# A graph network layer on one core: pass 1's constant row moved into the weights, its turned tiles kept, and the split repeated in passes 2 and 3

## The chip, the cores and the metric

The kernel runs on one core of a Trainium2 chip. The metric is device time in microseconds (us). The engines are TensorE (PE: matmuls and transposes), VectorE (DVE), ScalarE (ACT), GpSimd (POOL) and SyncE (SP, which only issues transfers). Each engine runs its own program in order, and the engines meet at semaphores.

## The reference

One layer for 50,000 nodes of 256 features and 25,000 weighted edges: a normalisation, two graph convolutions over its result, linear attention with a gate beside them, and a last sub-layer on the normalised sum.

```python
def _gcn_conv(x, W, b, src, dst, ew, n_nodes):
    ...
    norm = dinv[src2] * ew2 * dinv[dst2]
    xw = x @ W
    msg = xw[src2] * norm[:, None]
    out = jax.ops.segment_sum(msg, dst2, num_segments=n_nodes)
    return out + b
...
def _L0_mix_ref(x, Wqkv, Wproj, bproj, ln_g, ln_b, Wg1, bg1, Wg2, bg2):
    ...
    k = jax.nn.softmax(k, axis=1)
    context = jnp.einsum('bnhd,bnhv->bhdv', k, v)
    out = jnp.einsum('bnhd,bhdv->bnhv', q, context).reshape(b, n, c)
    ...
    xn = (x - mu) * jax.lax.rsqrt(var + 1e-05) * ln_g + ln_b
    hgate = jax.nn.gelu(xn @ Wg1 + bg1, approximate=False)
    gate = jax.nn.sigmoid(hgate @ Wg2 + bg2)
    return out * gate @ Wproj + bproj
...
xn = _layernorm(x, axis=-1)
x = x + _L0_gnn_ref(xn, edge_index, edge_weight, ...) + _L0_mix_ref(xn[None], ...)[0]
x = x + _L0_ffn_ref(_layernorm(x, axis=-1)[None], L0_ffn_weight, L0_ffn_bias)[0]
```

## The kernel before

The nodes stand in 98 tiles of 512, each as 128 partitions of 4 rows of 256. After a setup (weights, degrees; names `i_`) four passes go over all tiles: pass 1 (names `g_`) normalises x, turns each tile by TensorE transposes into features by nodes, and multiplies it with the merged weights `wpq`; pass 2 (`k_`) loads x again, normalises and turns it again, and forms keys, their exponentials and the attention's sums, and the edge messages of the first convolution; pass 3 (`m_`) takes the turned tiles that pass 2 stored and forms the gate, the attention's output, the projection and the messages of the second convolution; pass 4 (`f_`) is the last sub-layer. Every pass is one function `step(a)` for each engine, walked over the tiles; `a.t` is the tile, `a.ahead(k)` the tile k later, and the order of calls in `step` is the order of that engine's work. Tiles have rings of 2 (`a.b`) or 4 (`a.u`) buffers.

A product of fp32 accuracy is made of three matmuls of a shorter type: each operand is split into a rounded part ("hi", written by a copy) and the remainder ("lo", written by a subtraction), and hi·hi, hi·lo and lo·hi are added in PSUM (`product`). In passes 1 and 2 ScalarE writes `xTh` from the PSUM tile `pT` that the transposes fill (`first_parts`), and VectorE subtracts it from `pT` into `xTl` (`rest`). The normalised tile times the weights lacks a constant row, which a further small matmul per row block adds in pass 1 (`s_parts`, L725). In pass 1 POOL takes the powers of the variances (`tile_roots`, L582). In pass 2 SP stores `xTh` and `xTl` to DRAM, and in pass 3 SP loads them, so that pass 3 has no split of its own:

```python
def step(a):
    pe.wait_ge(xT_in[a.u], 64 * (a.i + 1))
    ...
    product(te, pH[:, :], whole(wg1g_s), whole(parts), True, True).then_inc(h_p, 1)
    ...
    edge_sums(a)
    projection(a.ahead(-1), 0)
    pe.wait_ge(hid_lo, a.t + 1)
```

In pass 3 VectorE scales the hidden layer (`scale_hidden`), ScalarE applies its function, VectorE writes its low half (`rest_of_hidden`, L1297), TensorE forms the gate (`pGt`), ScalarE its tanh (L1454), VectorE multiplies it in (`gated`, L1303) and splits the product (`rest_of_gated`, L1307); `join` adds the projection to the first convolution.

## Time and profile before

| | |
|---|---|
| median of three runs | 3415.76 us (3410.22 to 3417.28) |
| the profiled execution | 3416.07 us, span 3414.3 us |
| TensorE busy in the span | 3203.7 us (94%) |
| VectorE, ScalarE, POOL busy | 2698.1, 2144.2, 2075.2 us |

| stretch, us from the span's start | length | PE | DVE | ACT | POOL | DMA share |
|---|---|---|---|---|---|---|
| setup, 0 to 186 | 186 | 142.86 | 159.30 | 2.79 | 5.97 | 0.08 |
| pass 1, 186 to 893 | 707 | 685.56 | 523.86 | 475.14 | 423.49 | 0.62 |
| pass 2, 893 to 1765 | 872 | 858.67 | 697.17 | 692.95 | 591.22 | 1.01 |
| pass 3, 1765 to 2770 | 1005 | 932.41 | 741.35 | 501.29 | 596.12 | 0.97 |
| pass 4, 2770 to 3414 | 644 | 584.25 | 576.42 | 472.06 | 458.40 | 0.70 |

The columns of the second table are busy us of each engine in that stretch, and the mean busy share of the core's 16 DMA engines. A pass's length divided by 98 is about the time of a tile.

### The profile page before, as it was taken

To read this page: it belongs to the slowest core of one execution; us is meant where nothing else is said; L and a number is where in the kernel's file an instruction comes from. 1 tells how busy PE (TensorE), PEld (TensorE's weight loads), DVE (VectorE), ACT (ScalarE), POOL (GpSimd) and SP (SyncE) were. 2 spreads that over 40 slices of the span, in tenths; PEclk is the share of its full clock that TensorE was granted. 3 is DMA by queue.
4 is the path that set the end of the run, shared out by engine and by line. 5 is a ranking of instruction groups with operands and counts; after the bars stand their busy time and mean duration, and the time that the engine had idled before them with its cause. 6 is when DMAs were issued, how large, how long until landed. Compare 5 with 4: busy or idle time off the path is not lost. (4 is left out here: it accounts for less than half of the span.)

```text
span 3414.3 us, 68947 instructions
## 1 busy us (share of the span) xinstructions
PE 3203.7 (94%) x17506; PEld 2717.1 (80%) x17506; DVE 2698.1 (79%) x7635; ACT 2144.2 (63%) x4025; POOL 2075.2 (61%) x2383
## 2 busy tenths in 40 slices
PE   7879999999799999999989999999999969999998
PEld 4558888888688888888878888888888857777777
DVE  8967777777588888888857777777777769999997
ACT  0047777666588888888855555555555547777776
POOL 0046666666566676666645656666665647777776
PEclk9989999999899999999999999999999989999999
DMA  1046666666699999999979999999999957777775
GB/s 45 4 159 231 225 233 230 226 224 229 235 318 318 314 314 320 316 317 314 316 232 322 305 306 309 303 308 305 305 310 304 294 189 245 250 246 250 248 248 183
DMA packets 326632, 883.45 MB, mean 259 GB/s; under 512 B 47676, under 2 KB 125309, under 8 KB 326583
## 3 DMA queue, kind: packets, MB, share of 16 engines
q1 hardware_dynamic: 245047, 778.35, 65.9%
q0 software_dynamic: 81536, 104.53, 15.0%
q8 instruction: 20, 0.33, 0.0%
q14 instruction: 29, 0.24, 0.0%
HBM read 467.86 MB, written 414.85 MB: 259 GB/s over the span
## 5 line engine op out<-in xcount | busy, mean ns | idle before, releaser
L1224 POOL DMA_INDIRECT agg_d<-m_comb,m_rowi x196 | 330.9, 1688 | 324.7 <-ACT m_comb L1441 118.4
L877 POOL DMA_INDIRECT h_d<-k_comb,k_rowi x196 | 339.6, 1733 | 220.6 <-ACT k_comb L1105 177.9
L1526 POOL TENSOR_TENSOR f_x2b<-f_x,ffnb_row 128x256 f32<-128x256 f32 x392 | 357.2, 940 | 134.6 <-issue 72.1
L1624 PE MATMUL f_pA<-wabsT,f_absx 128*128 128x256 f32 x1568 | 370.9, 379 | 0.0
L582 POOL TENSOR_TENSOR g_roots<-g_ve,minus_half 128x8 f32<-128x8 f32 x98 | 164.1, 1675 | 322.6 <-DVE g_ve L657 313.1
L1008 PE MATMUL k_pG<-k_xn,k_en 128*128 128x256 f32 x1568 | 354.8, 379 | 1.4 <-ACT k_en L1099 1.4
L1624 PEld LDWEIGHTS f_pA<-wabsT,f_absx 128*128 128x128 f32 x1568 | 298.0, 190 | 41.9
L1008 PEld LDWEIGHTS k_pG<-k_xn,k_en 128*128 128x128 f32 x1568 | 290.3, 190 | 37.1 <-ACT k_en L1099 1.6
L763 ACT ACTIVATE g_qs<-g_pPQ,g_dv 128x256 f32<-128x256 f32 x392 | 185.6, 473 | 211.6 <-PE g_pPQ L725 153.2
L204 PE MATMUL g_pPQ<-wpq_hi,g_xTh 128*128 128x512 f32 x784 | 317.3, 405 | 0.0
L204 PE MATMUL g_pPQ<-wpq_lo,g_xTh 128*128 128x512 f32 x784 | 311.1, 397 | 0.0
L204 PE MATMUL g_pPQ<-wpq_hi,g_xTl 128*128 128x512 f32 x784 | 309.7, 395 | 0.0
L686 DVE SCALAR_TENSOR_TENSOR g_h<-g_qs,g_dv,g_pPQ 128x256 f32<-128x256 f32 x392 | 182.4, 479 | 126.6 <-ACT g_qs L763 125.8
L745 ACT ACTIVATE g_xn<-g_xt,g_roots 128x256 f32<-128x256 f32 x392 | 232.4, 594 | 38.7 <-DVE g_r L670 38.7
L858 POOL DMA_INDIRECT k_xg<-q_d,k_info x196 | 217.9, 1112 | 59.6 <-issue 59.3
L1212 POOL DMA_INDIRECT m_xg<-h_d,m_info x196 | 210.2, 1073 | 60.0 <-issue 60.0
L616 POOL DMA_INDIRECT g_dvd<-dinv_d,g_info x196 | 195.0, 995 | 66.6 <-issue 64.2
L204 PE MATMUL m_pZ<-wproj_hi,m_yTl 128*128 128x256 f32 x784 | 221.3, 282 | 0.0
L204 PE MATMUL m_pZ<-wproj_lo,m_yTh 128*128 128x256 f32 x784 | 220.5, 281 | 0.0
L1056 ACT ACTIVATE k_xn<-k_xt,k_roots 128x256 f32<-128x256 f32 x392 | 212.6, 596 | 11.8 <-DMA k_drow<-drow_d 11.8
L204 PE MATMUL m_pZ<-wproj_hi,m_yTh 128*128 128x256 f32 x784 | 220.0, 281 | 0.0
L1641 ACT ACTIVATE f_xf<-f_x,f_nmr,f_rstd 128x256 f32<-128x256 f32 x392 | 203.2, 600 | 22.5 <-DVE f_nmr L1571 22.5
(271 smaller groups left out, 9575.5 us busy)
## 6 DMA issues: line engine op xcount, KB each, us to landing
h_d<-g_h SPq DMA_DIRECT2D x98, 528.0 KB
m_h<-h_d SPq DMA_DIRECT2D x98, 528.0 KB, 4.8
g_xt<-in_x SPq DMA_DIRECT2D x98, 512.0 KB, 5.3
q_d<-g_qs SPq DMA_DIRECT2D x98, 512.0 KB
...
```

Of the source, the lines that this page charges most:

```text
L204: last = te.matmul(result, left(k, l), right(k, r), start=start and k == 0 and n == 0, stop=stop and k == 1 and n == len(PASSES) - 1)
L616: pool.indirect_dma_start(dvd[a.u][:, c:c + 1], None, dinv_d[:, :], where).then_inc(dvd_in, 16)
L745: done = a_.activation(xn[a.b][:, r, :], xt[a.u][:, r, :], ACT.Identity, bias=roots[a.u][:, 2 * ROWS + r:2 * ROWS + r + 1], scale=roots[a. ...
L858: pool.indirect_dma_start(xg[a.u][:, c, :], None, q_d[:, :], where).then_inc(g_in[a.u], 16)
L877: pool.indirect_dma_start(h1_d[:, :], where, comb[a.b][:, c, :], None, compute_op=ALU.add).then_inc(scattered, 16)
L1008: last = te.matmul(pG[:, c, :], en[a.b][:, r, c * P:(c + 1) * P], xn[a.u][:, r, :], start=r == 0, stop=r == ROWS - 1)
L1056: last = a_.activation(xn[a.u][:, r, :], xt[a.u][:, r, :], ACT.Identity, bias=roots[a.u][:, 2 * ROWS + r:2 * ROWS + r + 1], scale=roots[a. ...
L1212: pool.indirect_dma_start(xg[a.u][:, c, :], None, h1_d[:, :], where).then_inc(g_in[a.u], 16)
L1224: pool.indirect_dma_start(agg2_d[:, :], where, comb[a.b][:, c, :], None, compute_op=ALU.add).then_inc(scattered, 16)
L1526: last = pool.tensor_tensor(x2b[a.b][:, r, :], x2[a.u][:, r, :], ffnb_row[:, :], ALU.add)
L1624: last = te.matmul(halves(pA)[:, r, :], absx[a.b][:, k, r * P:(r + 1) * P], wabsT[:, k, :], start=False, stop=r % 2 == 1 and k == 1)
L1641: last = a_.activation(xf[a.b][:, r, :], x2[a.u][:, r, :], ACT.Identity, bias=nmr[a.u][:, r:r + 1], scale=rstd[a.u][:, r:r + 1])
```

## The change

Pass 1. The weights' rows have their last row subtracted in the setup (six more loads that repeat one row over the partitions), and the constant row takes the place of the last weight row. The last column of the normed tile is a one, written once by POOL; so `s_parts` and its matmuls are gone. ScalarE copies the turned tile out of PSUM as it is (`xTf`, a ring of 4); SP stores it to DRAM (`xT_d`, 512 KB per tile), and VectorE makes both parts from it.

Pass 2. Normalisation and transposes are gone. SP loads x and the turned tile; ScalarE makes `xTh` and VectorE `xTl`. The sums of exponentials use raw x, with the scale of each row put into ScalarE's copy of the exponentials (`take_exps`); ScalarE and VectorE form `base` from raw x, two rows each. `xTh` and `xTl` are no longer stored; VectorE writes the row numbers of the scatter into `info_all`.

Pass 3. SP loads the turned tile (512 KB, before 2 of 512 KB); ScalarE and VectorE make both parts a third time, and TensorE's step begins with a wait for VectorE's part. The count of equal rows (`rowf`) is gone; POOL copies the row numbers instead. A few operations ahead of the pass are new (`gmean`).

```diff
@@ setup, VectorE
-                v.tensor_tensor(wpq[:, :, 0:D], w1[:, :, :], w2[:, :, :], ALU.add)
                 for c in range(2):
-                    v.tensor_scalar(wg1g[:, c, :], wg1[:, c, :], lngc[:, c:c + 1], None, ALU.mult)
+                    v.tensor_tensor(w1[:, c, :], w1[:, c, :], w1_last[:, :], ALU.subtract)
+                    v.tensor_tensor(wpq[:, c, 0:D], w2[:, c, :], w2_last[:, :], ALU.subtract)
+                    v.tensor_tensor(wqkv[:, c, 0:2 * D], wqkv[:, c, 0:2 * D], wqk_last[:, :], ALU.subtract)
...
+                v.scalar_tensor_tensor(wpq[:, 1, 0:D], s_row[:, :], ident[:, P - 1:P], wpq[:, 1, 0:D], ALU.mult, ALU.add).then_inc(split_r, 1)
@@ pass 1, SP, POOL, VectorE, TensorE, ScalarE
+                    sp.wait_ge(xT_r, 2 * (a.t + 1))
+                    sp.dma_start(of_tile(xT_d, a.t), xTf[a.u][:, :, :].rearrange("p c n -> p (c n)")).then_inc(xT_out[a.u], 16)
...
                 for b in range(2):
+                    pool.memset(xn[b][:, :, D - 1:D], 1.0)
                     last = pool.memset(h1[b][:, :, :], 0.0)
                 last.then_inc(zeroed, 1)
...
-                    for c in range(2):
-                        dve.wait_ge(hi_r, 2 * a.t + c + 1)
-                        last = v.tensor_tensor(xTl[a.b][:, c, :], pT[:, c, :], xTh[a.b][:, c, :].bitcast(f32), ALU.subtract)
-                    last.then_inc(lo_r, 1)
+                    dve.wait_ge(xT_r, 2 * (a.t + 1))
+                    after(dve, pq_p, ROWS * (a.t - 1))
+                    v.tensor_copy(xTh[a.b][:, :, :], xTf[a.u][:, :, :]).then_inc(hi_r, 1)
+                    dve.wait_ge(hi_r, a.t + 1)
+                    v.tensor_tensor(xTl[a.b][:, :, :], xTf[a.u][:, :, :], xTh[a.b][:, :, :].bitcast(f32), ALU.subtract).then_inc(lo_r, 1)
...
-                        product(te, pPQ[:, r, :], rows_of(parts, r), whole(wpq_s), True, False)
-                        te.matmul(pPQ[:, r, 0:D], ones[:, :], s_parts[:, 0, :], start=False, stop=True).then_inc(pq_p, 1)
-
+                        product(te, pPQ[:, r, :], rows_of(parts, r), whole(wpq_s), True, True).then_inc(pq_p, 1)
+
+                pe.wait_ge(zeroed, 1)
                 transposes(At(0, 0))
...
-                        a_.activation(xTh[a.b][:, c, :], pT[:, c, :], ACT.Copy).then_inc(hi_r, 1)
+                        a_.activation(xTf[a.u][:, c, :], pT[:, c, :], ACT.Copy).then_inc(xT_r, 1)
@@ pass 2, VectorE, TensorE, ScalarE
-                    v.scalar_tensor_tensor(xb[a.b][:, :, :], xn[a.u][:, :, :], KEEP * KEEP, xt[a.u][:, :, :], ALU.mult, ALU.add).then_inc(xb_r, 1)
+                    for r in DVE_ROWS:
+                        last = v.tensor_scalar(xb[a.b][:, r, :], xt[a.u][:, r, :], roots[a.u][:, ROWS + r:ROWS + r + 1],
+                                               roots[a.u][:, 2 * ROWS + r:2 * ROWS + r + 1], ALU.mult, ALU.add)
...
                     keys(a)
-                    transposes(a.ahead(1))
                     exp_sums(a.ahead(-1))
...
-                    for r in range(0, ROWS, 2):
-                        scale = tailmask[:, 0:1] if a.fixed() and a.t == TILES - 1 else 1.0
-                        last = a_.activation(en[a.b][:, r:r + 2, :], pE[:, r // 2, :].rearrange("p (r n) -> p r n", r=2), ACT.Copy, scale=scale)
+                    for r in range(ROWS):
+                        factor = last_rstd if a.fixed() and a.t == TILES - 1 else roots[a.u]
+                        last = a_.activation(en[a.b][:, r, :], pE[:, r // 2, (r % 2) * D:(r % 2 + 1) * D], ACT.Copy, scale=factor[:, r:r + 1])
@@ pass 3, VectorE, TensorE, ScalarE
+                def rest(a):
+                    if not a.live():
+                        return
+                    dve.wait_ge(hi_r, a.t + 1)
+                    v.tensor_tensor(xTl[a.b][:, :, :], xTf[a.u][:, :, :], xTh[a.b][:, :, :].bitcast(f32), ALU.subtract).then_inc(lo_r, 1)
+
...
                     gated(a)
+                    rest(a.ahead(1))
                     rest_of_gated(a)
...
-                    pe.wait_ge(xT_in[a.u], 64 * (a.i + 1))
+                    pe.wait_ge(lo_r, a.t + 1)
                     after(pe, hpre_r, a.t)
...
                     take_sums(a)
+                    first_parts(a.ahead(1))
                     act.wait_ge(gate_p, a.t + 1)
```

VectorE's program in pass 1, a tile's end and the next one's beginning. Before (`g_xTl` is the low part, `g_h` the first convolution's rows, `g_roots` and `g_ve` the tile's roots):

```order
L677 TENSOR_TENSOR g_xTl<-g_pT,g_xTh 128x512 [waits hi_r] x2
L684 COPY g_h<-g_dv 128x4 [waits dv_r]
L686 SCALAR_TENSOR_TENSOR g_h<-g_qs,g_dv,g_pPQ 128x256 [waits q_r] x3
L666 SCALAR_TENSOR_TENSOR g_roots<-g_mv,g_roots 128x4 [waits root_r]
L667 TENSOR_TENSOR g_ve<-g_ve,g_roots 128x4
L670 TENSOR_TENSOR g_r<-g_ve,g_roots 128x4 [waits nmr_steps]
```

and now:

```order
L705 CAST g_xTh<-g_xTf 128x1024 [waits pq_p,xT_r]
L707 TENSOR_TENSOR g_xTl<-g_xTf,g_xTh 128x1024 [waits hi_r]
L713 COPY g_h<-g_dv 128x4 [waits dv_r]
L715 SCALAR_TENSOR_TENSOR g_h<-g_qs,g_dv,g_pPQ 128x256 [waits q_r] x3
L694 SCALAR_TENSOR_TENSOR g_roots<-g_mv,g_roots 128x4 [waits root_r]
L695 TENSOR_TENSOR g_ve<-g_ve,g_roots 128x4
L698 TENSOR_TENSOR g_r<-g_ve,g_roots 128x4 [waits nmr_steps]
```

The rounding now stands ahead of the subtraction on VectorE, and the rest follows as it did.

TensorE's program in pass 2, from the end of the keys (`k_pK`) of a tile to the next tile's keys. Before:

```order
L198 MATMUL k_pT<-ident,k_xn 128x128 [waits k_lo_r,k_xn_r]
L1008 MATMUL k_pG<-k_xn,k_en 128x256 [waits en_r]
L1019 MATMUL k_pC<-k_msg_hi,k_same 128x256 [waits k_comb_r,k_mlo_r,k_same_r]
...
L1028 MATMUL k_pE<-ident,k_eT 128x128 [waits en_r,e_r]
...
L204 MATMUL k_pK<-k_xTh,wk_hi 128x512 [waits e_r,k_lo_r]
```

and now:

```order
L207 MATMUL k_pK<-k_xTh,wk_lo 128x512
L1044 MATMUL k_pG<-k_xt,k_en 128x256 [waits en_r]
L1055 MATMUL k_pC<-k_msg_hi,k_same 128x256 [waits k_comb_r,k_mlo_r,k_same_r]
...
L1064 MATMUL k_pE<-ident,k_eT 128x128 [waits en_r,e_r]
...
L207 MATMUL k_pK<-k_xTh,wk_hi 128x512 [waits e_r,k_lo_r]
```

The sums of exponentials now follow the keys at once.

VectorE's program in pass 3, from the hidden layer's low half (`m_hid_s`) to the next tile's coefficients (`m_c`). Before:

```order
L1297 TENSOR_TENSOR m_hid_s<-m_hid,m_hid_s 64x512 [waits hid_hi]
L1284 SCALAR_TENSOR_TENSOR m_msg_lo<-m_xg,m_c,m_msg_hi 128x256 [waits m_mhi_r]
...
L1318 SCALAR_TENSOR_TENSOR m_zb<-m_h,m_dd,m_pZ 128x256 [waits z_p]
...
L1303 SCALAR_TENSOR_TENSOR m_yT<-m_gT,m_pO 128x1024 [waits ylo_r,gate_r,o_p]
L1307 TENSOR_TENSOR m_yTl<-m_yT,m_yTh 128x1024 [waits yhi_r]
L1256 TENSOR_TENSOR m_c<-m_info,m_xg 128x2 [waits m_info_r]
```

and now:

```order
L1326 TENSOR_TENSOR m_hid_s<-m_hid,m_hid_s 64x512 [waits hid_hi]
L1307 SCALAR_TENSOR_TENSOR m_msg_lo<-m_xg,m_c,m_msg_hi 128x256 [waits m_mhi_r]
...
L1347 SCALAR_TENSOR_TENSOR m_zb<-m_h,m_dd,m_pZ 128x256 [waits z_p]
...
L1332 SCALAR_TENSOR_TENSOR m_yT<-m_gT,m_pO 128x1024 [waits ylo_r,gate_r,o_p]
L1315 TENSOR_TENSOR m_xTl<-m_xTf,m_xTh 128x1024 [waits m_hi_r]
L1336 TENSOR_TENSOR m_yTl<-m_yT,m_yTh 128x1024 [waits yhi_r]
L1289 TENSOR_TENSOR m_c<-m_info,m_xg 128x2 [waits m_info_r]
```

The next tile's low part `m_xTl` stands behind `m_yT`, and the first matmul of TensorE's step in this pass has the wait `m_lo_r` in place of that for the load.

## Rows read from the trace of the kernel before

**Rows 1.** Stretches of passes 1 to 3: length, busy us by engine, PEclk, DMA share, GB/s.

```profile
400.00:600.00 200.00, 200.00 (x1042) 168.95 (x1041) 152.49 (x579) 141.54 (x290) 122.91 (x199) 1.00 0.66 230
1200.00:1400.00 200.00, 200.00 (x1149) 177.08 (x1148) 162.94 (x483) 161.63 (x367) 138.44 (x138) 1.00 1.03 317
2200.00:2400.00 200.00, 189.55 (x1094) 163.84 (x1093) 150.62 (x382) 103.28 (x162) 122.62 (x121) 1.00 1.00 307
```

**Rows 2.** Timeline of TensorE in pass 1: start, us, instruction.

```profile
231.27 1.03 PE L198 MATMUL g_pT<-ident,g_xn 128*128 128x128 f32 x8
...
238.08 0.28 PE L725 MATMUL g_pPQ<-s_parts,ones 128*128 128x256 f32 x1
238.20 1.03 PE L198 MATMUL g_pT<-ident,g_xn 128*128 128x128 f32 x8
```

**Rows 3.** Timeline of VectorE and POOL in pass 1, one tile.

```profile
407.79 1.29 DVE L677 TENSOR_TENSOR g_xTl<-g_pT,g_xTh 128x512 fp32r<-128x512 f32 x2
409.00 0.16 DVE L684 COPY g_h<-g_dv 128x4 f32<-128x4 f32 x1
...
410.56 0.48 DVE L686 SCALAR_TENSOR_TENSOR g_h<-g_qs,g_dv,g_pPQ 128x256 f32<-128x256 f32 x1 [0.62 <-ACT g_qs L763]
...
412.07 0.48 DVE L686 SCALAR_TENSOR_TENSOR g_h<-g_qs,g_dv,g_pPQ 128x256 f32<-128x256 f32 x1 [0.58 <-ACT g_qs L763]
...
408.16 1.68 POOL L582 TENSOR_TENSOR g_roots<-g_ve,minus_half 128x8 f32<-128x8 f32 x1 [2.11 <-DVE g_ve L657]
```

**Rows 4.** Groups of VectorE's instructions in the setup: busy us, mean ns.

```profile
L450 DVE TENSOR_TENSOR wpq_lo<-i_wpq,wpq_hi 128x1024 fp32r<-128x1024 f32 x1 | 1.2, 1226 | 0.0
...
L446 DVE CAST wpq_hi<-i_wpq 128x1024 fp32r<-128x1024 f32 x1 | 0.7, 685 | 0.0
```

**Rows 5.** Timeline of TensorE in pass 2.

```profile
1301.83 1.03 PE L198 MATMUL k_pT<-ident,k_xn 128*128 128x128 f32 x8
1302.70 3.62 PE L1008 MATMUL k_pG<-k_xn,k_en 128*128 128x256 f32 x16
```

**Rows 6.** Timeline of TensorE in pass 3, one tile.

```profile
2300.35 0.39 PE L204 MATMUL m_pH<-m_xTh,wg1g_hi 128*128 128x512 f32 x1
...
2306.78 0.28 PE L204 MATMUL m_pZ<-wproj_hi,m_yTl 128*128 128x256 f32 x1
2307.59 0.50 PE L1397 MATMUL m_pGt<-m_hid_s,wg2s_hi 128*128 128x512 f32 x1 [0.53 <-DVE m_hid_s L1297]
...
2310.27 0.39 PE L204 MATMUL m_pH<-m_xTh,wg1g_hi 128*128 128x512 f32 x1
```

**Rows 7.** Timeline of ScalarE and VectorE in pass 3, the same tile.

```profile
2308.82 1.27 ACT L1454 ACTIVATE m_gT<-m_pGt,bg2c 128x512 f32<-128x512 f32 x2 [1.29 <-PE m_pGt L1398]
...
2310.18 1.22 DVE L1303 SCALAR_TENSOR_TENSOR m_yT<-m_gT,m_pO 128x1024 f32<-128x1024 f32 x1 [0.95 <-issue]
```

**Rows 8.** Pass 4's power; lines L1517 and L684: min/median/max ns.

```profile
2782.06 1.22 DVE L1549 TENSOR_TENSOR f_x<-f_zbt,f_a2t 128x1024 f32<-128x1024 f32 x1
...
2782.33 1.81 POOL L1517 TENSOR_TENSOR f_rstd<-f_ve,minus_half 128x4 f32<-128x4 f32 x1 [2.53 <-DVE f_ve L1565]
...
L1517 POOL TENSOR_TENSOR f_rstd<-f_ve,minus_half x98: 1007/1017/1848, 2778.0 to 3386.7; 128x4 f32<-128x4 f32 x98
...
L684 DVE COPY g_h<-g_dv x98: 152/163/186, 204.2 to 880.6; 128x4 f32<-128x4 f32 x98
```

**Rows 9.** A stretch early in pass 2, columns as in rows 1.

```profile
912.00:914.00 2.00, 0.00 (x0) 0.00 (x0) 1.27 (x3) 1.99 (x7) 0.00 (x0) 1.00 0.45 167
```

**Rows 10.** Timeline of TensorE and POOL at the start of pass 1.

```profile
196.30 1.97 PE L198 MATMUL g_pT<-ident,g_xn 128*128 128x128 f32 x8 [22.78 <-ACT g_xn L745]
...
198.65 1.89 POOL L631 MEMSET g_h<- 128x1056 f32 x2
...
203.53 0.63 PE L204 MATMUL g_pPQ<-wpq_hi,g_xTl 128*128 128x512 f32 x1
203.96 0.63 PE L204 MATMUL g_pPQ<-wpq_hi,g_xTh 128*128 128x512 f32 x1
```

More of the change, by code:

```diff
@@ L467, in _ @@
                 ch.end()
-                for n, parts in enumerate((s_parts, c_parts, e_parts)):
+                for n, parts in enumerate((c_parts, e_parts)):
                     for r in range(2):
@@ L570, in _ @@
                     sp.wait_ge(rows_out[b], 32 * (TILES // 2))
+                for u in range(4):
+                    sp.wait_ge(xT_out[u], 16 * ((TILES + 3 - u) // 4))
                 sp.wait_ge(r2_out, 16)
@@ L765, in step @@
                 def step(a):
-                    first_parts(a.ahead(1))
+                    take_turned(a.ahead(1))
                     for r in range(ROWS):
@@ L883, in step @@
                     of_edges(a.ahead(4))
-                for u in range(3):
-                    of_roots(At(0, u))
                 for u in range(4):
@@ L893, in _ @@
                     gathers(At(0, u))
+                pool.wait_ge(st_r, 1)
+                for u in range(3):
+                    of_roots(At(0, u))
                 walk(pool, step)
@@ L985, in _ @@
                 te = nc.tensor
-                def transposes(a):
-                    if a.live():
-                        pe.wait_ge(xn_r, a.t + 1)
-                        after(pe, lo_r, a.t)
-                        turn(te, pT, xn[a.u], xT_p)
                 def keys(a):
@@ L1007, in exp_sums @@
                         for r in range(ROWS):
-                            last = te.matmul(pG[:, c, :], en[a.b][:, r, c * P:(c + 1) * P], xn[a.u][:, r, :],
+                            last = te.matmul(pG[:, c, :], en[a.b][:, r, c * P:(c + 1) * P], xt[a.u][:, r, :],
                                              start=r == 0, stop=r == ROWS - 1)
@@ L1037, in step @@
                     exp_rows(a)
-                transposes(At(0, 0))
                 walk(pe, step)
@@ L1045, in _, with base @@
                 a_ = nc.scalar
-                def normalize(a, rows):
+                def base(a):
                     if not a.live():
                         return
-                    if 0 in rows:
-                        act.wait_ge(x_in[a.u], 32 * (a.i + 1))
-                        act.wait_ge(roots_r, a.t + 1)
-                        after(act, g_p, a.t - 3)
-                        after(act, xb_r, a.t - 3)
-                    for r in rows:
-                        last = a_.activation(xn[a.u][:, r, :], xt[a.u][:, r, :], ACT.Identity,
-                                             bias=roots[a.u][:, 2 * ROWS + r:2 * ROWS + r + 1], scale=roots[a.u][:, r:r + 1])
-                    if ROWS - 1 in rows:
-                        last.then_inc(xn_r, 1)
+                    act.wait_ge(x_in[a.u], 48 * (a.i + 1))
+                    act.wait_ge(roots_r, a.t + 1)
+                    after(act, tile_out[a.b], 16 * a.uses())
+                    for r in ACT_ROWS:
+                        last = a_.activation(xb[a.b][:, r, :], xt[a.u][:, r, :], ACT.Identity,
+                                             bias=roots[a.u][:, 2 * ROWS + r:2 * ROWS + r + 1], scale=roots[a.u][:, ROWS + r:ROWS + r + 1])
+                    last.then_inc(xb0_r, 1)
                 def first_parts(a):
@@ L1063, in first_parts @@
                         return
+                    act.wait_ge(x_in[a.u], 48 * (a.i + 1))
                     after(act, k_p, a.t - 1)
-                    after(act, tile_out[a.b], 48 * a.uses())
-                    for c in range(2):
-                        act.wait_ge(xT_p, 2 * a.t + c + 1)
-                        a_.activation(xTh[a.b][:, c, :], pT[:, c, :], ACT.Copy).then_inc(hi_r, 1)
+                    a_.activation(xTh[a.b][:, :, :], xTf[a.u][:, :, :], ACT.Copy).then_inc(hi_r, 1)
                 def first_of_messages(a):
@@ L1112, in step @@
                     exps(a)
-                    normalize(a.ahead(2), (2, 3))
+                    base(a.ahead(1))
                     take_sums(a)
-                normalize(At(0, 0), range(ROWS))
                 first_parts(At(0, 0))
                 first_of_messages(At(0, 0))
-                normalize(At(0, 1), range(ROWS))
+                base(At(0, 0))
                 act.wait_ge(init, 1)
@@ L1436, in first_of_messages, with first_parts @@
                     last.then_inc(mhi_r, 1)
+                def first_parts(a):
+                    if not a.live():
+                        return
+                    act.wait_ge(xT_in[a.u], 48 * (a.i + 1))
+                    after(act, o_p, a.t - 1)
+                    a_.activation(xTh[a.b][:, :, :], xTf[a.u][:, :, :], ACT.Copy).then_inc(hi_r, 1)
                 def take_sums(a):
```

186 lines of the change are left out of this document (106 added, 80 removed).

## The prediction

> **What bounds the kernel now.** I read the busy times of one quiet stretch of 200 us in each of passes 1 to 3 first [rows 1]. The reader is to see that TensorE is busy for all of the 200 us in passes 1 and 2, so there a tile takes as long as TensorE's instructions for it and no less; in pass 3 it is busy for 189.55 us, so something else sets the tile's length. The transfers keep the DMA engines 0.66 busy in pass 1 and fully busy in passes 2 and 3. Then I read single tiles. Pass 1: transposes to transposes, 231.27 to 238.20, is 6.93 us, back to back [rows 2]. Pass 2 is back to back in the same way [rows 5]. Pass 3: 2300.35 to 2310.27 is 9.92 us, with one hole of 0.53 us ahead of the gate's matmuls at 2307.59, which wait for VectorE's low half of the hidden layer [rows 6], while VectorE's `gated` waits for ScalarE's tanh of these matmuls' result [rows 7]. A loop through three engines sets the third pass's tile.
>
> **Pass 1: the constant row.** Four constant matmuls per tile go. Each takes 0.12 us of TensorE's time (238.08 to the transposes at 238.20 [rows 2]), so 0.465 us per tile with the other three, which sit at the same spacing. TensorE's tile falls from 6.92 to 6.455 us. VectorE takes over ScalarE's rounding. Before, its `rest` took 1.21 us (407.79 to the copy at 409.00 [rows 3]). Now it is a CAST of 128x1024 and a subtraction of 128x1024 with both operands in SBUF: the setup has both, 0.685 and 1.226 us [rows 4]; with about 0.1 us for the wait between them, and 0.08 us of overlap with what follows, 1.95 us. VectorE's idle time in a tile is 0.62 + 0.58 us [rows 3], so its tile without these is 6.92 − 1.20 − 1.21 + 1.95 = 6.46 us: the same as TensorE's new 6.455. With two engines that close, I take 6.5 us, −0.42 us per tile, **−41 us** over 98 tiles. Bounds: −46 (TensorE alone) and 0. ScalarE's copies keep their number and size (only the output changes), and the normalisation is one column narrower, so it stays as it was.
>
> The store of the turned tile adds 512 KB per tile to three transfers of about that size. At 0.66 of 6.92 us, these take 4.56 us of the engines, so a fourth makes about 6.1 us of the 6.5. This is an estimate; it fits, with little left. SP issues it between the load and the store of the tile before; what queues behind it is that store, which is needed only two tiles later.
>
> **Pass 2.** The eight transposes go: 1301.83 to 1302.70, 0.87 us of TensorE per tile [rows 5]. Nothing replaces them on TensorE; the exponentials' sums use raw rows, their normaliser moved into ScalarE's copies of the exponentials. ScalarE loses four normalisations of 128x256; it and VectorE share `base`, two rows each. Scaling by rows makes four copies of two, while the high part is one copy in place of two. VectorE's subtraction now has 128x1024 in SBUF (1.226 [rows 4]) in place of two halves. By their busy times [rows 1], 162.94 and 161.63 us of 200, both engines are at about 7.1 us of a tile before; what each gains and loses is about equal, and they stay under 7.86 us. The transfers fall by 1 MB out and rise by 512 KB in. So the tile goes from 8.73 to 7.86, 98 × 0.87 = **−85 us**; bounds −85 and −65, since VectorE, ScalarE and TensorE then all stand within a microsecond of each other and a wait can show.
>
> **Pass 3: the split moved here.** Before, TensorE's tile began when the high and the low parts had been loaded, long ahead. Now ScalarE rounds (behind its copy of the edge sums, early enough), and VectorE's `rest` of tile t+1 makes the low part. But it stands behind `gated` of tile t in VectorE's program, which waits for the gate of tile t; and TensorE's next tile waits for `rest`. So the whole of one tile becomes one chain:
> TensorE from its first matmul to the gate's matmuls, 2300.35 to the end of the last one ahead of the hole, 2306.78 + 0.12 = 2306.90: 6.55 us [rows 6]; gate's matmuls to the first tanh, 2307.59 to 2308.82: 1.23; tanh 1.27, to 2310.09; 0.09 until `gated` at 2310.18 [rows 7]; `gated` 1.22, of which 1.14 until the next instruction starts; `rest` 1.23 [rows 4]; 0.05 until TensorE starts. The sum is 11.56 us against 9.92: +1.64 per tile, **+160 us**. Nothing hides it: while VectorE does this, TensorE has only the second half of a projection (what stands there before 2310.27 [rows 6], some 1.6 us) and then nothing for some 2.2 us. The hidden layer, which was late before, no longer is: it is ready well ahead of the 6.55 us. Bounds: +145 (each hand-over at no cost, 11.40 us) and +175 (0.15 us more of hand-overs). What queues behind `rest` on VectorE is the low part of the gated tile, needed for the projection later in the next tile, so no second wait comes from it. Loads of 512 KB less per tile help nothing in a pass bound by this loop. The chain for `rowf` leaves VectorE (four small operations) at a place where VectorE would wait anyway: 0.
>
> **Edges.** TensorE now waits for POOL's zeroing before its first transposes, 200.54 instead of 196.30 [rows 10], with some 1 us in setup for the subtractions of the last row: about **+5 us**; bounds 0 and +8. The starts of passes 2 and 3 lose and gain an operation each, which I put at 0.
>
> **Sum.** The profiled execution took 3416.07 us, 0.3 above the median of the three runs. 3416 − 41 − 85 + 160 + 5 = **3455 us**. Its own range: low 3416 − 46 − 85 + 145 = 3430; high 3416 − 10 − 65 + 165 + 6, about 3510.
>
> **The rivals.** (a) *VectorE and POOL hold each other up in pass 1.* In the last pass, POOL's power (1.017 us by the median) took 1.81 us when it came at 2782.33, inside VectorE's addition of two SBUF tiles at 2782.06, and ended 0.86 us after that one's end [rows 8]. In pass 1 the power of 1.68 us starts at 408.16, 0.37 us after `rest` [rows 3]: now inside the CAST. If it waits for the CAST's end and then holds out the subtraction, `rest` is 0.68 + 1.57 + 1.15 = 3.4 us, 3.3 with the ends overlapping, and VectorE's tile is 6.46 + 1.3, about 7.7 us: +0.78 per tile instead of −0.42, a total of 3416 + 76 − 85 + 160 + 5 = **3572 us**. Against it: the small copy at 409.00 starts in the middle of the power and takes 0.16 us, at most 0.186 in 98 tiles [rows 3, 8], so the power does not hold out every VectorE operation for its length. Chance 0.20.
> The Trainium skill, page "SBUF — State Buffer", section "Who interferes with whom", states the rule outright: a VectorE instruction in a two-port mode (a cast between SBUF tiles can be in one), or with two SBUF inputs against a GpSimd instruction that reads SBUF, shares a port pair with it, and the one that issues first keeps the other out for all of its length. The wait of the power in the last pass agrees; the undisturbed copy does not.
> (b) *Transfers bound pass 1 or hold up pass 2.* A store more on engines that would be 0.94 busy: if pass 1 gains nothing, 3455 + 41 = **3496 us**. In pass 2 the engines were already fully busy and TensorE did not wait [rows 1], which speaks against it. 0.09.
> (c) *TensorE's clock falls in the idle time of pass 3.* A stretch of 2 us without a matmul, 912 to 914, kept the full clock [rows 9], so 2.2 us once a tile should too. If it fell to the lower of its two levels for some nine matmuls per tile, at 0.43 instead of 0.23 us each (the start of pass 1, 203.53 to 203.96 [rows 10]), it would cost 1.7 us, another 160: about **3615 us**. 0.05.
> (d) *The other sign.* TensorE is not held by `rest` at all: the low part of t+1 comes while the tile's other work still runs, as the loaded one did, and pass 3 keeps its 9.92 us (or gains by the lighter loads). Then 3455 − 160 = **3295 us**. It decides as soon as pass 3's tile grows by less than 121/98 = 1.23 us. For it: ScalarE's half is early. Against it: every instruction in the chain stands in one engine's order or behind a wait, and each duration is a measured one. 0.04.
>
> **How the numbers follow.** The forecast has 0.62, the rivals 0.20, 0.09, 0.05 and 0.04. 3455 is the likeliest. The range from 3428 to 3580 holds the forecast, (a) and (b), and leaves out (c), (d) and some of the tails. The three runs lie within 0.2% of each other, and less than that can't be told from no change. Faster by more than that takes (d) or two terms off at once: 0.04; within it, below 3423: 0.03; slower: 0.93.
>
> **What would show it.** Right: in pass 1, no constant matmul and a tile near 6.5 us; in pass 2, transposes gone and 7.9 us; in pass 3, a tile of 11.6 us whose first matmul waits for VectorE's low part after an idle 2.2 us, TensorE's busy time there down to some 165 of 200 us. Wrong: a power of over 2 us in pass 1 with a subtraction of over 2 us behind it (a); DMA engines at 1.0 and loads landing late in pass 1 (b); a granted clock below 1 in pass 3 (c); matmuls of pass 3 that don't wait for `rest` (d).

## The result and the profile after

The changed kernel took 3758.57 us (median of four runs, 3753.43 to 3765.14) against 3414.66 before: 1.101 times the time, 95% interval 1.0988 to 1.1031. The sign was forecast; the size, +344 us in place of +39, lies outside the range of 3428 to 3580.

Where it went is read from the first and the last tile of each pass. From a pass's first to its last product matmul of a kind, before and after: pass 1 682.2 and 764.7 us, pass 2 850.8 and 829.9, pass 3 961.7 and 1231.7; what lies between the passes, with pass 4, makes the other +9.9 of the spans' 341.5. So the four terms of the sum came out as **+82** (forecast −41), **−21** (−85), **+270** (+160) and **+10** (+5). Divided by 97 tiles: 7.88, 8.56 and 12.70 us per tile, against 7.03 (with the slow start of the pass), 8.77 and 9.91.

The stretches of 200 us that answer to [rows 1], with the same columns; the times lie in passes 1, 2 and 3 as before:

```profile
400.00:600.00 200.00, 174.99 (x824) 139.04 (x823) 158.68 (x513) 118.94 (x254) 134.10 (x178) 0.97 0.78 270
...
1200.00:1400.00 200.00, 188.08 (x976) 161.73 (x975) 156.33 (x511) 147.58 (x349) 141.35 (x140) 0.98 0.94 261
...
2200.00:2400.00 200.00, 167.31 (x864) 142.15 (x862) 129.16 (x223) 97.09 (x143) 101.78 (x112) 0.91 0.73 200
```

TensorE now waits in all three passes: it lost its place as the bound of passes 1 and 2, so that what was taken from it there was had only in part (pass 2) or not at all (pass 1). No other engine is near 200 us either, and in passes 1 and 2 the DMA share is below that of pass 2 before. What is left are loops through waits.

**Pass 1.** The timeline of POOL in the changed kernel (L636 is `coefs`, L643 the gather, L621 the copy `g_dv`):

```profile
423.98 0.20 POOL L636 TENSOR_TENSOR info_all<-g_info,g_dvd 128x2 f32 x1 [1.38 <-DMA g_dvd<-dinv_d,g_info]
424.73 1.04 POOL L643 DMA_INDIRECT g_dvd<-dinv_d,g_info  x1 [0.55 <-issue]
426.07 0.95 POOL L643 DMA_INDIRECT g_dvd<-dinv_d,g_info  x1 [0.30 <-issue]
427.02 0.20 POOL L621 COPY g_dv<-dv_all 128x4 f32 x1
...
431.89 0.20 POOL L636 TENSOR_TENSOR info_all<-g_info,g_dvd 128x2 f32 x1 [1.19 <-DMA g_dvd<-dinv_d,g_info]
432.70 1.04 POOL L643 DMA_INDIRECT g_dvd<-dinv_d,g_info  x1 [0.62 <-issue]
434.05 1.35 POOL L643 DMA_INDIRECT g_dvd<-dinv_d,g_info  x1 [0.31 <-DVE g_ve L685]
435.40 0.49 POOL L621 COPY g_dv<-dv_all 128x4 f32 x1
```

The idle time before `coefs` is ended by the landing of the gather issued one tile before. Behind `coefs` stands the next gather, and behind that the copy that ScalarE needs for its q rows. In the timeline of ScalarE that is the longest wait of the tile:

```profile
436.00 0.47 ACT L793 ACTIVATE g_qs<-g_pPQ,g_dv 128x256 f32<-128x256 f32 x1 [3.53 <-POOL g_dv L621]
```

and TensorE's transposes wait for the normalisation that stands behind these q rows in ScalarE's program. TensorE's waits from 200 to 985 us (us in total, times, longest; in the kernel before they are 4.2 us from 200 to 900):

```profile
PE g_pT L201 <- ACT g_xn L774: 105.8, 71, 7.0
```

In the timeline of SP, the four transfers of a tile are issued from 424.47 to 427.33 us, around the gather's 424.73 to 427.02:

```profile
424.47 0.33 SPq L573 DMA_DIRECT2D q_d<-g_qs  x1
425.08 0.33 SPq L575 DMA_DIRECT2D h_d<-g_h  x1
425.69 0.42 SPq L564 DMA_DIRECT2D g_xt<-in_x  x1
426.39 0.94 SPq L581 DMA_DIRECT2D xT_d<-g_xTf  x1
```

The transfers' view of 400 to 600 us gives the gather's median time to landing, first before and then after:

```profile
g_dvd<-dinv_d,g_info POOLq DMA_INDIRECT x57, 2.5
```

```profile
g_dvd<-dinv_d,g_info POOLq DMA_INDIRECT x52, 5.6
```

From `coefs` to `coefs` it is 0.20 + 0.55 + 1.35 until the second gather's issue, and 5.6 until that lands: 7.7 of the 7.88 us. In 90 of the 98 tiles the landing ends POOL's wait. By the same sum, before, 0.2 + 0.2 + 1.35 + 2.5 is 4.3 us in this stretch, well below 6.92, and the loop can't be seen there.

In the second half of the same pass it can. At the 57th tile POOL pauses for 3.15 us ahead of the second gather, for no wait that the profile shows:

```profile
601.43 0.95 POOL L616 DMA_INDIRECT g_dvd<-dinv_d,g_info  x1 [3.15 <-issue]
```

Up to there the kernel before takes 6.93 us per tile. Behind it the gather is issued among the transfers, lands in 4.8 us (the median from 600 to 800 us), and the loop's sum is 0.2 + 0.65 + 1.35 + 4.8, which is 7.0; the 38 tiles from 597 us on take 7.03 us in the mean:

```profile
g_dvd<-dinv_d,g_info POOLq DMA_INDIRECT x57, 4.8
```

So this loop already stood at TensorE's length in half of the pass, and with such a landing a tile of 6.46 us was not to be had.

**Pass 2.** The timeline of POOL (L911 is the scatter):

```profile
1249.94 1.59 POOL L911 DMA_INDIRECT h_d<-k_comb,k_rowi  x1 [0.31 <-DVE info_all L968]
...
1257.28 1.89 POOL L911 DMA_INDIRECT h_d<-k_comb,k_rowi  x1 [2.80 <-DMA h_d<-k_comb,k_rowi]
1259.47 1.75 POOL L911 DMA_INDIRECT h_d<-k_comb,k_rowi  x1 [0.30 <-DVE k_xb L944]
...
1266.05 2.01 POOL L911 DMA_INDIRECT h_d<-k_comb,k_rowi  x1 [1.89 <-DMA h_d<-k_comb,k_rowi]
```

A tile's two scatters may start when those of the tile before have landed, since they may add to the same rows. From 1257.28 to 1266.05 are 8.77 us: 3.94 of issuing, 4.8 of landing. The landing ends the wait in 36 of the 98 tiles; in many of the others ScalarE's copy of the sums (`k_comb`) does. POOL's waits from 1000 to 1800 us, in total, times and longest, and ScalarE's for the gathers that POOL issues behind its scatters (before, there are none of these):

```profile
POOL h_d L911 <- DMA h_d<-k_comb,k_rowi: 63.2, 33, 3.5
POOL h_d L911 <- ACT k_comb L1134: 58.3, 35, 4.2
...
ACT k_msg_hi L1106 <- DMA k_xg<-q_d,k_info: 100.2, 52, 4.8
```

**Pass 3.** Timelines of TensorE, ScalarE and VectorE; these answer to [rows 6, 7]:

```profile
2313.15 0.50 PE L207 MATMUL m_pH<-m_xTh,wg1g_hi 128*128 128x512 f32 x1 [2.16 <-DVE m_xTl L1315]
...
2321.36 0.39 PE L1432 MATMUL m_pGt<-m_hid_s,wg2s_hi 128*128 128x512 f32 x1
...
2326.27 0.51 PE L207 MATMUL m_pH<-m_xTh,wg1g_hi 128*128 128x512 f32 x1 [2.16 <-DVE m_xTl L1315]
...
2332.94 0.40 PE L1432 MATMUL m_pGt<-m_hid_s,wg2s_hi 128*128 128x512 f32 x1
...
2337.84 0.51 PE L207 MATMUL m_pH<-m_xTh,wg1g_hi 128*128 128x512 f32 x1 [2.16 <-DVE m_xTl L1315]
...
2322.49 1.27 ACT L1497 ACTIVATE m_gT<-m_pGt,bg2c 128x512 f32<-128x512 f32 x2 [0.96 <-PE m_pGt L1433]
...
2323.86 1.22 DVE L1332 SCALAR_TENSOR_TENSOR m_yT<-m_gT,m_pO 128x1024 f32<-128x1024 f32 x1 [1.42 <-issue]
2325.00 1.22 DVE L1315 TENSOR_TENSOR m_xTl<-m_xTf,m_xTh 128x1024 fp32r<-128x1024 f32 x1
```

The tile that starts at 2326.27 takes 11.57 us, the one at 2313.15 takes 13.12. Both wait 2.16 us for `m_xTl` at the end, and from the gate's matmuls on they are alike (4.90 and 4.91 us). They differ ahead of the gate's matmuls: 6.67 and 8.21 us. Stretches of 2 us in them, columns as in [rows 1]:

```profile
2314.00:2316.00 2.00, 2.00 (x7) 1.56 (x6) 2.00 (x6) 1.00 (x3) 1.42 (x4) 0.58 0.28 72
2316.00:2318.00 2.00, 2.00 (x6) 1.57 (x6) 1.20 (x3) 1.26 (x2) 0.00 (x0) 0.57 0.86 209
2318.00:2320.00 2.00, 2.00 (x13) 1.73 (x13) 0.90 (x3) 0.01 (x1) 0.00 (x0) 1.00 1.00 375
...
2328.00:2330.00 2.00, 2.00 (x10) 1.62 (x9) 1.64 (x4) 1.50 (x4) 0.84 (x4) 1.00 0.80 154
```

In the long tile the matmuls resume at 2313.15, and in the two stretches from 2314 to 2318 the granted clock is 0.58 and 0.57 in the mean, so most of that time it is at the lower of its two levels, 1.2 GHz; seven and six matmuls get through 2 us where ten do in the short one. Of the 95 distances between such first matmuls in the pass, 27 are 11.57 to 11.60 us, 67 are 13.10 to 13.14, and one is 14.09.

### The profile page after: what moved, and what is told of

Same layout as the page of the kernel before. It is cut to its first block and busy times, and to the rows that moved or that the text cites. A ratio compares the mean times of both kernels' runs of the same rounds, so it can differ in the third digit from the quotient of the medians.

```text
span 3755.8 us, 66528 instructions
## 1 busy us (share of the span) xinstructions
PE 3230.4 (86%) x16330; PEld 2678.3 (71%) x16330; DVE 2811.7 (75%) x7251; ACT 2159.6 (58%) x4025; POOL 2203.6 (59%) x2483
## 5 line engine op out<-in xcount | busy, mean ns | idle before, releaser
L1256 POOL DMA_INDIRECT agg_d<-m_comb,m_rowi x196 | 315.6, 1610 | 556.1 <-ACT m_comb L1483 519.6
L911 POOL DMA_INDIRECT h_d<-k_comb,k_rowi x196 | 327.6, 1671 | 188.2 <-DMA h_d<-k_comb,k_rowi 72.0
L1044 PE MATMUL k_pG<-k_xt,k_en 128*128 128x256 f32 x1568 | 355.7, 380 | 3.8 <-ACT k_en L1128 3.7
L1044 PEld LDWEIGHTS k_pG<-k_xt,k_en 128*128 128x128 f32 x1568 | 296.0, 190 | 52.3 <-ACT k_en L1128 7.0
L1347 DVE SCALAR_TENSOR_TENSOR m_zb<-m_h,m_dd,m_pZ 128x256 f32<-128x256 f32 x392 | 169.8, 473 | 200.3 <-PE m_pZ L207 200.3
L1239 POOL DMA_INDIRECT m_xg<-h_d,m_info x196 | 272.0, 1388 | 60.1 <-DMA agg_d<-m_comb,m_rowi 32.9
L207 PE MATMUL m_pH<-m_xTh,wg1g_hi 128*128 128x512 f32 x196 | 97.0, 495 | 215.1 <-DVE m_xTl L1315 215.1
L643 POOL DMA_INDIRECT g_dvd<-dinv_d,g_info x196 | 215.5, 1099 | 93.0 <-issue 84.1
L774 ACT ACTIVATE g_xn<-g_xt,g_roots 128x255 f32<-128x255 f32 x392 | 232.1, 594 | 25.6 <-DVE g_r L698 25.6
L1332 DVE SCALAR_TENSOR_TENSOR m_yT<-m_gT,m_pO 128x1024 f32<-128x1024 f32 x98 | 119.6, 1221 | 139.6 <-issue 137.2
L201 PE MATMUL g_pT<-ident,g_xn 128*128 128x128 f32 x784 | 109.3, 284 | 131.9 <-ACT g_xn L774 105.8
```

What stands on the lines that cost most here:

```text
L207: last = te.matmul(result, left(k, l), right(k, r), start=start and k == 0 and n == 0, stop=stop and k == 1 and n == len(PASSES) - 1)
L643: pool.indirect_dma_start(dvd[a.u][:, c:c + 1], None, dinv_d[:, :], where).then_inc(dvd_in, 16)
L774: done = a_.activation(xn[a.b][:, r, 0:D - 1], xt[a.u][:, r, 0:D - 1], ACT.Identity, bias=roots[a.u][:, 2 * ROWS + r:2 * ROWS + r + 1], sc ...
L911: pool.indirect_dma_start(h1_d[:, :], where, comb[a.b][:, c, :], None, compute_op=ALU.add).then_inc(scattered, 16)
L1044: last = te.matmul(pG[:, c, :], en[a.b][:, r, c * P:(c + 1) * P], xt[a.u][:, r, :], start=r == 0, stop=r == ROWS - 1)
L1239: pool.indirect_dma_start(xg[a.u][:, c, :], None, h1_d[:, :], where).then_inc(g_in[a.u], 16)
```

## The experiments

Each run is one execution of a changed program beside one of the kernel before (3411 to 3416 us in these runs), except the combination, which was timed in five rounds.

**1. Pass 3's split two tiles ahead.** When `gated` of tile t runs, tile t's parts have been used, so their buffers are free for tile t+2.

```diff
-                    rest(a.ahead(1))
+                    rest(a.ahead(2))
...
-                    first_parts(a.ahead(1))
+                    first_parts(a.ahead(2))
```

(The tiles 0 and 1 are split ahead of the loop.)

> The changed kernel, with pass 3's split (ScalarE's copy and VectorE's rest) made for the tile two ahead in place of one ahead, at the same places. Theory (rest of tile t+1 behind gated of tile t puts a whole tile in one chain, and TensorE's clock falls in the idle 2.2 us of it): TensorE no longer waits for rest, pass 3 goes from 12.70 back to 9.9 to 10.1 us per tile, the granted clock there back to 0.99 or more, -255 to -275 us: 3485 to 3505 us. Rival (it is the additional work itself: 1.2 us of VectorE and 1.05 us of ScalarE in the loop): the tile stays at 11 us or above, 3595 us or more.

3488.98 us, −270. The stretch in pass 3:

```profile
2200.00:2400.00 200.00, 189.41 (x1093) 163.59 (x1091) 162.01 (x283) 121.94 (x183) 121.84 (x140) 1.00 0.90 253
```

TensorE's 189.41 us are those of before (189.55), with VectorE at 162 in place of 151: the added split costs nothing in itself, since VectorE does it while it would wait for ScalarE's half of the gated tile (1.20 us per tile before, 0.07 here). The whole +270 is the place of `rest`, with what the place does to the clock.

**2. The clock by itself.** Eight matmuls where TensorE waits:

```diff
+                    for n in range(8 if not (a.fixed() and a.t == 0) else 0):
+                        te.matmul(pH[:, :], ones[:, :], c_parts[:, :, :].rearrange("p a n -> p (a n)"), start=True, stop=True)
                     pe.wait_ge(lo_r, a.t + 1)
```

> The changed kernel, with eight matmuls of 128x512 more per tile in pass 3, at the place where TensorE waits for rest, into a bank that is overwritten behind them (they change no result). Theory (of the 2.78 us that pass 3's tile grew, 1.64 is the chain of waits and the other 1.1 is TensorE's clock, which falls in the idle 2.2 us): with TensorE busy there, the granted clock in pass 3 stays at 0.99 or more and the tile falls from 12.70 to 11.6 to 11.9 us although there is more work: -80 to -110 us, 3650 to 3680 us. Rival (the hand-overs are longer than the rows of before say, and the clock is no cause): no gain, 3750 us or more.

3651.28 us, −107, with more work. The granted clock in pass 3 is 1.00:

```profile
2200.00:2400.00 200.00, 194.89 (x1076) 164.06 (x1075) 140.29 (x242) 106.27 (x156) 111.44 (x120) 1.00 0.79 219
```

So of +270 about 107 are the clock and 163 the chain of waits.

**3. POOL's `coefs` a tile later.** The gather gets one tile more to land; its semaphore is one for even and one for odd tiles.

```diff
-                    coefs(a.ahead(-1))
+                    coefs(a.ahead(-2))
```

> The changed kernel, with POOL's coefs in pass 1 for the tile two behind in place of one behind, so that the gather of the degrees has a tile more to land. Theory (POOL waits for the gather's landing, the next gather is issued behind that wait, and ScalarE's q rows wait for POOL's copy behind it: a loop of gather, landing, gather): pass 1 goes from 7.88 to 6.5 to 6.8 us per tile, -105 to -135 us: 3625 to 3655 us. Rivals (VectorE's two new operations and POOL's power hold each other up, or the fourth transfer binds the DMA engines): the tile stays at 7.5 us or above, 3720 us or more.

3619.61 us, −139, 5 us below the theory's range. Pass 1 takes 6.54 us per tile, and TensorE is busy throughout:

```profile
400.00:600.00 200.00, 200.00 (x990) 163.75 (x989) 180.86 (x619) 151.57 (x309) 139.90 (x217) 1.00 0.93 326
```

The gather still lands late (4.0 us), with the DMA engines at 0.93; it only isn't waited for any more. The four transfers fit.

**4. The removed constant matmuls, put back into that kernel** (adding another constant, so that the result isn't the reference's):

```diff
-                        product(te, pPQ[:, r, :], rows_of(parts, r), whole(wpq_s), True, True).then_inc(pq_p, 1)
+                        product(te, pPQ[:, r, :], rows_of(parts, r), whole(wpq_s), True, False)
+                        te.matmul(pPQ[:, r, 0:D], ones[:, :], c_parts[:, 0, :], start=False, stop=True).then_inc(pq_p, 1)
```

> The kernel of the run with coefs two behind (3619.6 us), with one matmul of 128x256 per row block back at the place of the removed constant one (it adds another constant, so the result is wrong). Theory (with the gather out of the way TensorE sets pass 1's tile, so the four constant matmuls are worth their 0.465 us): pass 1 from 6.54 to 6.95 to 7.05 us per tile, +40 to +50 us: 3660 to 3670 us. Rival (VectorE or the transfers set it as well, and the removed work is worth little): below 3640 us.

3667.72 us, +48; pass 1 at 6.99 us per tile, +0.45. That is the fold's price, as forecast, once TensorE sets the tile.

**5. The fold alone.** The kernel before, without the constant matmuls (the constant row is missing from the result):

> The kernel before, with pass 1's constant matmuls taken out and nothing else (so the constant row is missing from the result). Theory (the fold of the constant row is worth its 0.465 us per tile as long as POOL's gather is issued ahead of SP's transfers and lands early): pass 1 from 6.92 to 6.45 to 6.55 us per tile, 3365 to 3380 us, the gather's landing under 3 us. Rival (a faster TensorE alone moves the gather behind SP's transfers): pass 1 at 6.8 us or above, 3400 us or more, landing over 4 us.

3393.45 us, −21; the landing and the pass are about the rival's, the time is neither's: pass 1 goes to 6.79 us per tile (7.03 before, start included), half of the 0.465. The gather's landing has changed (400 to 600 us):

```profile
g_dvd<-dinv_d,g_info POOLq DMA_INDIRECT x58, 4.6
```

A faster TensorE alone moved SP's transfers to the gather: in that run they are issued at 433.12 to 434.76 us and the gather at 433.99 to 436.30, while before, at the times of [rows 3], the gather was issued from 410.18 to 412.47 and the transfers from 412.21 to 413.90.

But 6.79 is the mean of two kinds of stretches. From 248 to 586 us the tiles take 6.80 us in the mean, with the landing at 4.6: the loop's sum, 0.2 + 0.6 + 1.35 + 4.6, is 6.75. At the 57th tile POOL pauses again (6.20 us), and from 609 to 838 us all 36 tiles take 6.47 to 6.49 us, the forecast's 6.46, with the landing at 2.5 (600 to 800 us):

```profile
g_dvd<-dinv_d,g_info POOLq DMA_INDIRECT x62, 2.5
```

So the fold is worth its 0.45 where the gather lands early, and 0.13 to 0.23 where it lands late (6.80 against 6.93 and 7.03).

**6. A store more, without the split.** In the kernel before, and then in the kernel of 5, the q rows are stored a second time:

```diff
                     sp.dma_start(tile_rows(q_d, a.t), flat(qs[a.b])).then_inc(rows_out[a.b], 16)
+                    sp.dma_start(tile_rows(q2_d, a.t), flat(qs[a.b])).then_inc(rows_out[a.b], 16)
```

> The kernel before, with the q rows of pass 1 stored a second time, to a tensor that nothing reads (512 KB per tile more, all else the same). Theory (a fourth transfer of 512 KB per tile alone makes the small gather land late, and POOL's loop does the rest): the gather's landing goes from 2.5 to 5 us or more and pass 1 from 6.92 to 7.5 us or more per tile: 3470 to 3510 us. Rival (it is the new operations on VectorE, or their meeting with POOL): the DMA engines take it in their idle third, and the time stays within 10 us of 3415.

3433.02 us, +22, neither of the two. From 400 to 600 us the landing stays at 2.7 us and TensorE at 200.00 of 200 us, with the DMA share at 0.84, and up to 590 us the tiles take 6.93 us as before. From 597 us on, where the kernel before has the late landing too, they take 7.36 us in the mean of 38 against 7.03, with a landing of 5.0 (600 to 800 us): these are the 12 us that pass 1's products take more from first to last. 7 us more pass from the last of them to pass 2's first. So a transfer more doesn't by itself make the gather late, but where the gather is issued among the transfers it lengthens the loop.

> The kernel before, without the constant matmuls and with the q rows of pass 1 stored a second time (the fold's time and the fourth transfer, without the split's new place). If the fourth transfer and the faster TensorE together make the gather land late: landing over 4 us, pass 1 at 7.3 us or above, 3450 us or more. If it takes the split on VectorE as well: landing under 3.5 us, pass 1 at 6.45 to 6.7 us, 3370 to 3405 us.

3406.78 us; landing 4.9 us (400 to 600 us), 6.93 us per tile. The landing is that of the first alternative, the time that of neither, and again it is a mean: 6.48 us per tile up to 330 us and from 622 us on, 7.26 from 331 to 598.

**7. The changed kernel without the fourth transfer** (from the second tile on a store of 32 KB in its place; passes 2 and 3 load the first tile's copy each time, so the other tiles' rows are left out):

```diff
+                        sp.dma_start(of_tile(xT_d, a.t)[:, 0:64], xTf[a.u][:, 0, 0:64]).then_inc(xT_out[a.u], 16)
```

> The changed kernel, with the store of the turned tile in pass 1 cut to 32 KB from the second tile on, and passes 2 and 3 loading the first tile's copy each time (so all their rows but the first tile's are wrong). Theory (the gather of pass 1 lands late because it is issued behind SP's four transfers; without the fourth it lands in time): pass 1 falls from 7.88 to 6.5 to 6.8 us per tile: 3625 to 3660 us, and the gather's landing from 5.6 to under 4 us. Rival (the store is not what makes it late, but the place that the gather has come to against the other three): pass 1 stays at 7.3 us or above, 3700 us or more.

3682.39 us, between the two: 7.09 us per tile, landing 4.7. The loop's sum, 0.2 + 0.6 + 1.35 + 4.7, is 6.85.

**8. Who delays POOL.** First ScalarE writes the rounded part in pass 1 again, beside its copy; then VectorE's subtraction also reads from PSUM again, and TensorE's transposes wait for it, with the store kept.

```diff
+                        a_.activation(xTh[a.b][:, c, :], pT[:, c, :], ACT.Copy).then_inc(hi_r, 1)
...
-                    v.tensor_copy(xTh[a.b][:, :, :], xTf[a.u][:, :, :]).then_inc(hi_r, 1)
```

> The changed kernel, with pass 1's rounded part written by ScalarE from PSUM again (beside its copy of the turned tile), and only the subtraction on VectorE. If VectorE's rounding is what shifts POOL's gather (its CAST delays POOL's power and copies): pass 1 falls from 7.88 to 6.5 to 7.0 us per tile, 3625 to 3675 us. If the store and the loop of POOL are enough: it stays at 7.5 us or above, 3720 us or more.

3759.59 us, 7.83 us per tile: taking the rounding off VectorE, for two copies more on ScalarE, gains nothing, though the forecast thought most about that operation. POOL's second gather there, while VectorE subtracts from 432.62 on for 1.23 us:

```profile
432.71 1.96 POOL L643 DMA_INDIRECT g_dvd<-dinv_d,g_info  x1 [0.30 <-issue]
```

```diff
-                    v.tensor_tensor(xTl[a.b][:, :, :], xTf[a.u][:, :, :], xTh[a.b][:, :, :].bitcast(f32), ALU.subtract).then_inc(lo_r, 1)
+                    for c in range(2):
+                        dve.wait_ge(xT_r, 2 * a.t + c + 1)
+                        last = v.tensor_tensor(xTl[a.b][:, c, :], pT[:, c, :], xTh[a.b][:, c, :].bitcast(f32), ALU.subtract)
```

> The kernel of the run with rounding on ScalarE (3759.6 us), with VectorE's subtraction in pass 1 reading the turned tile from PSUM again (two of 128x512), as in the kernel before; the store of the turned tile stays. If VectorE's subtraction with both operands in SBUF holds up POOL (there, the second gather's issue takes 1.8 to 2.0 us in place of 0.95), and so lengthens POOL's loop: that issue returns to 1.0 us, pass 1 falls from 7.83 to 6.9 to 7.2 us per tile (as in the run of before with no constant and one store more, 6.93): 3665 to 3700 us. If it is the place of the fourth transfer in SP's queue that makes the difference: pass 1 stays at 7.5 us or above, 3725 us or more.

3726.71 us: the second gather's issue is at 0.94 to 0.96 us in all tiles (in the run before, 35 of the 98 take over 1.2 us), as the first alternative says, but pass 1 is at 7.61 us per tile, 0.22 less, as the second says. So the subtraction from SBUF does hold POOL up, but that is the small part; the landing, 5.4 us, is the large one.

**9. Pass 2 without the wait for the last scatter.** Even and odd tiles scatter to two tensors, one of which nobody reads (half of the messages are left out of the result).

```diff
-                    after(pool, scattered, 32 * a.t)
+                    after(pool, scattered[a.b], 32 * a.uses())
...
-                        pool.indirect_dma_start(h1_d[:, :], where, comb[a.b][:, c, :], None, compute_op=ALU.add).then_inc(scattered, 16)
+                        pool.indirect_dma_start((h1_d, h1o_d)[a.b][:, :], where, comb[a.b][:, c, :], None, compute_op=ALU.add).then_inc(scattered[a.b], 16)
```

> The changed kernel, with pass 2's scatters going to two tensors in turn, so that a scatter waits for the one before the last to land and not for the last (the messages of every other tile are left out of the result). Theory (pass 2's tile is now a loop of POOL: two scatters issued, 3.9 us, and the landing of the last, 4.7 us, before the next may be issued): pass 2 goes from 8.56 to 7.9 to 8.0 us per tile, -55 to -65 us: 3693 to 3705 us. Rival (the split on ScalarE and VectorE, or the loads, set the tile): it stays within 0.15 us of 8.56, 3745 us or more.

3683.50 us, −75, of which some 65 lie in pass 2; pass 2 is at 7.89 us per tile, near the forecast's 7.86, with TensorE at 200.00 of 200 us and the DMA engines at 0.99:

```profile
1200.00:1400.00 200.00, 200.00 (x1071) 175.19 (x1071) 171.89 (x557) 161.55 (x383) 170.84 (x153) 1.00 0.99 286
```

POOL's wait for the last scatter is what kept 0.67 of the 0.87 us, also in the tiles where the profile names another wait; ScalarE's waits for the gathers behind it go with it (from 102.6 us in the pass to 1.8).

**10. Edits 1 and 3 together.**

> The changed kernel with both edits: pass 3's split two tiles ahead, and POOL's coefs in pass 1 two tiles behind. If the two causes are separate, their gains add: 3758 - 139 - 270 is 3345 to 3360 us, 1.5 to 2.0% faster than the kernel before (pass 1 near 6.5, pass 2 still near 8.5, pass 3 near 9.9 us per tile). Rival (one hides the other, for example by the transfers of a faster pass 1 or by the clock): above 3390 us.

3349.97 us (3344.21 to 3362.83), 0.982 times the kernel before, interval 0.9805 to 0.9839. The gains add, and this version beats both. Its passes take 6.54, 8.45 and 9.93 us per tile.

## Why the prediction was wrong

**Pass 1 (−41 forecast, +82 measured).** The step that failed is "VectorE's tile [...] is 6.46 us: the same as TensorE's new 6.455. With two engines that close, I take 6.5 us". TensorE's price holds (6.54 in experiment 3, 0.45 for the constant in experiment 4); VectorE's 6.46 isn't shown, since it doesn't bind there (180.86 of 200 us busy). But the two engines were not all that could bind. POOL stood at 123 of 200 us in [rows 1] and I took its idle time as free. A wait for a transfer's landing is no busy time, and neither is it hidden: a loop of gather, landing, gather was 4.3 us long in the first half of the pass and 7.0 in the second, and became 7.7. Two things lengthened it, the landing by 3 us, as the transfers fell on the gather (experiments 5 and 6), and POOL's own steps (experiment 8). Rival (b) had the place right and the mechanism wrong: no transfer was short of bandwidth, since the four of them fit into 6.54 us. What splits 6.79, 6.93, 7.09, 7.61 and 7.83 us in the runs apart is in part how many tiles fall in stretches with an early landing (experiments 5 and 6). What puts a stretch into one kind or the other, beside POOL's pause, and what that pause is, stays open.

**Rival (a)** fell in the form it was put. VectorE's subtraction is never held up by POOL's power; the other way round it is. The spreads over 98 tiles, min, median and max in ns:

```profile
L705 DVE CAST g_xTh<-g_xTf x98: 677/694/1036, 201.7 to 960.5; 128x1024 fp32r<-128x1024 f32 x98
...
L707 DVE TENSOR_TENSOR g_xTl<-g_xTf,g_xTh x98: 1224/1226/1228, 202.4 to 961.2; 128x1024 fp32r<-128x1024 f32 x98
...
L609 POOL TENSOR_TENSOR g_roots<-g_ve,minus_half x98: 1650/1676/2476, 190.1 to 947.4; 128x8 f32<-128x8 f32 x98
```

The rule of the Trainium skill, page "SBUF — State Buffer", section "Who interferes with whom", that the two lock each other out agrees for POOL's side: in 17 tiles the power starts within the CAST and takes 1.86 to 2.03 us, in two it starts within the subtraction and takes 2.48, 0.8 more than its median. That the one that waits comes next, and would then hold out VectorE's subtraction, no tile here shows. The CAST does wait, for another instruction: 22 of the 98 take 0.76 to 1.04 us, and all of these began within a gather's issue. That section also gives, as inferred only, that a subtraction of two SBUF tiles doesn't disturb the writing of a gather's descriptors. The first run of experiment 8 doesn't speak against it: the 59 issues that had begun ahead of a subtraction take 0.94 to 1.04 us, as without one. What waits is an issue that begins while VectorE subtracts, like the one of 1.96 us; 43 of these end 0.8 us behind the subtraction's end.

**Pass 2 (−85, −21).** The failing step is "So the tile goes from 8.73 to 7.86". TensorE's 7.86 is right (experiment 9). The step weighs TensorE, VectorE and ScalarE and leaves out POOL, whose scatter has to wait for the one before to land. While TensorE's 8.73 us set the tile, that landing ended only 2.0 us of POOL's idle time in the 200 us of [rows 1]. Now, where the landing ends the wait, issuing 3.94 and landing 4.83 make 8.77 in the tile shown. Before, the last landing came 3.4 us behind the second issue, in the median of the pass, and 3.9 now; why it is later isn't shown.

**Pass 3 (+160, +270).** The chain was right to 0.04 us: 11.56 forecast, 11.57 to 11.60 in the tiles at full clock, in which `rest`'s place in VectorE's order does what was said, and experiment 2 gives 163 us to it. That close a fit is partly luck: from the first matmul to the gate's it took 6.67 us where the sum has 6.55, and from the gate's to the first tanh 1.13 where it has 1.23. The step that failed is that of rival (c), "so 2.2 us once a tile should too": I took the clock's behaviour from one idle stretch [rows 9], which it outlived. The same trace has one that it did not, at the start of pass 3: 2.23 us without a matmul, and behind it a granted clock of 0.50. The row of TensorE's timeline and the stretch:

```profile
1785.50 0.50 PE L204 MATMUL m_pH<-m_xTh,wg1g_hi 128*128 128x512 f32 x1 [2.23 <-DVE wM_lo L1347]
...
1788.00:1790.00 2.00, 2.00 (x6) 1.63 (x5) 1.56 (x9) 1.97 (x4) 0.00 (x0) 0.50 1.03 393
```

From 1784 to 1786 us, in the idle time, it was still at 1.00; so an idle stretch that itself shows 1.00, like that of [rows 9], doesn't tell what comes behind it. In the changed kernel it fell behind an idle 2.16 us in 67 of 95 tiles, at 1.52 us each. The price of 1.7 us per tile was about right, the chance of 0.05 was not, and that the forecast and this rival would hold in turn, tile by tile, was not among the cases.

**Edges (+5, +10).** The start of pass 1 took 2.7 us of the 5 (first product at 205.3 us for 202.5). The term that was mis-sized is the start of pass 3, which I put at 0: it takes 8.3 us more from the last keys to the first gate product. The forecast's own high end, about 3510, takes −10, +165 and +6 us where the bounds given are 0, +175 and +8; those make 3534, and the measured time lies far above either.

The other sign, rival (d), came nowhere near as the change stands; experiment 1 is that case made true.
